# The terms of the first block of pairs move from GpSimd to VectorE, and their sum moves one group earlier on TensorE

## The chip, the core and the metric

The kernel runs on one core of one Trainium2 chip. The metric is the device time of one execution in microseconds (us). The engines of the core are TensorE (PE in the rows, with its weight loads as PEld), VectorE (DVE), ScalarE (ACT), GpSimd (POOL) and SyncE (SP, which only issues transfers here). Each runs its own list of instructions in order. They meet at counters, the semaphores: `x.wait_ge(s, n)` holds engine x until counter s has reached n, and `.then_inc(s, 1)` raises s when an instruction is done.

## The reference, cut to what matters

The program embeds 8 x 64 image patches and 8 x 128 text tokens, runs a rotating recurrence over the 192 tokens of each of 8 sequences, then a mixture of experts, linear attention and a second mixture of experts. The change lies in the recurrence:

```python
def step(h, xs):
    b_t, d_t, u_t = xs
    h_new = d_t[:, None, None] * _rodrigues(b_t, h) + u_t   # a 3x3 matrix times h, plus u_t
    return (h_new, h_new)
_, states = jax.lax.scan(step, h0, xs)                      # over T = 192 tokens
```

The state is 64 vectors of three numbers for each of the 8 sequences. In the kernel these 512 vectors lie as 128 partitions x 4 columns (`NCH`).

## The kernel before, in words

Each step's 3x3 matrix and the vector added to it form a 3x4 block, and all of them lie in one array `Mt[partition, t, column, row, 4]` in SBUF. The 192 steps are assembled in three chunks of 64 (`TCH`). Chunk 0 is made by VectorE. Chunks 1 and 2 are made by GpSimd (products, `quaternion`), TensorE (sums in PSUM, `assemble`) and ScalarE (copies from PSUM into `Mt`, `keep_diagonal`, `keep_off`). When a chunk is whole, `m_ready` goes up by one: 2 means that chunk 1 is there.

VectorE runs the scan itself. A step is `product` (matrix times state, L1276) and `total` (sum over the row, L1283), each for two halves of the columns in turn. Steps 0 to 79 go singly (`steps`). The last 112 steps go as 56 pairs (`pair_steps`), in 7 blocks of 8 pairs (`PBLK`; `PAIR0` = 80 is the first step of the first pair): the two matrices of a pair are first multiplied, and VectorE then advances two steps at once. A pair's matrix product is a sum of three terms (k = 0, 1, 2) and the second step's vector:

- GpSimd makes the terms of a block with nine multiplications of 128 elements per partition (three rows r for each k, L672). Both factors are read from `Mt` in SBUF, and the result goes to `term[b % 2]`, so that two blocks have room. From block 2 on it first waits until the sum of block b - 2 is made (`pair_mm`).
- TensorE adds them in PSUM with the identity as weights (`pair_sums`, L2049 for the terms, L2051 for the vector).
- ScalarE copies the sum to SBUF (`keep_pairs`, L924) and raises `pair_ready`, for which `pair_steps` waits.

The order around the change is written out by hand. TensorE assembles chunk 1, then chunk 2. Of chunk 2 it makes the diagonal, then three off-diagonal groups r = 0, 1, 2 (L2080 and L2085, about one PSUM bank each), with `pair_sums(0)` ahead of group r = 2. Then come `patches_back` (the patch rows of the states, L2095), `pair_sums(1)`, two transposes of the patch rows (`t_pair(2, ...)`, L1818), for which VectorE must first have added those rows to `h` (L1325, behind the first block of pairs), and then the sums of blocks 2 to 6. ScalarE copies in the same order; its copy of the first 64 states (`keep_states(1)`, L949) stands ahead of the three off-diagonal copies and waits until the product of step 64 has been made. GpSimd ends chunk 2's products (L634), makes the terms of all seven blocks, and then the odd rows of 41 pairs (L682 to L685), on which, with VectorE's own odd rows (L1340, L1344), `odd_ready` waits. TensorE's transposition of the states (L2132) waits for both, and all that follows in the program hangs on it.

Of the kernel before, what the change touches and what calls it, by code (L numbers as in the profile page):

```python
# [28 lines left out]
ALU = mybir.AluOpType  # L29
# [3 lines left out]
P = 128  # L33
# [10 lines left out]
NCH = 4  # L44
# [12 lines left out]
TCH = 64  # L57
NCHUNK = T // TCH
PBLK = (8,) * 7
PAIRS = sum(PBLK)  # L60
PAIR0 = T - 2 * PAIRS
# [30 lines left out]
def build(nc, x, out):  # L92
    ctx = ExitStack()
    with ctx:
# [3 lines left out]
        def sem(name):  # L98
            return ctx.enter_context(nc.semaphore(name))
# [107 lines left out]
        Mt = mraw.rearrange("p (t a r c) -> p t a r c", a=NCH, r=3, c=4)  # L207
# [55 lines left out]
        term = [[of_pairs(reg3, (3 * b + k) * PBLK[0], PBLK[0]) for k in range(3)] for b in range(2)]  # L263
# [84 lines left out]
        dve_self = sem("dve_self"); act_self = sem("act_self"); pool_self = sem("pool_self")  # L348
        scan_self = [sem("scan_self_a"), sem("scan_self_b")]
        ring_ready = sem("ring_ready"); hist_copied = sem("hist_copied")  # L350
        term_ready = sem("term_ready"); pair_mm = sem("pair_mm"); pair_ready = sem("pair_ready")
        odd_ready = sem("odd_ready"); odd_mult = sem("odd_mult")

        var_ready = sem("var_ready"); std_ready = sem("std_ready"); rstd_ready = sem("rstd_ready")
# [7 lines left out]
        m_ready = sem("m_ready"); cs_ready = sem("cs_ready"); w2_ready = sem("w2_ready"); rd_ready = sem("rd_ready"); neg_ready = sem("neg_ready"); twice_ready = sem("twice_ready")  # L362
# [95 lines left out]
        def dec2(c, n):  # L458

            return chunk(dec, c).unsqueeze(1).to_broadcast([P, n, NCH, TCH])  # L460

        def entries(c, sl):
            return Mf[:, sl, :, c * TCH:(c + 1) * TCH]

        def theta2(ns, eng, link, c):

# [131 lines left out]
        def _(pool):  # L598
# [61 lines left out]


            for b, n in enumerate(PBLK):
                i0 = PAIR0 + 2 * sum(PBLK[:b])
                first, second = Mt[:, i0:i0 + 2 * n:2], Mt[:, i0 + 1:i0 + 2 * n:2]
                pool.wait_ge(m_ready, (i0 + 2 * n - 1) // TCH + 1)
                if b == 0:
                    pool.wait_ge(ev_act, 12)
                if b >= 2:
                    pool.wait_ge(pair_mm, b - 1)
                for k in range(3):  # L670
                    for r in range(3):
                        ins = nc.gpsimd.tensor_tensor(term[b % 2][k][:, 0:n, :, r, :],  # L672
                                                      second[:, :, :, r, k:k + 1].to_broadcast([P, n, NCH, 4]),
                                                      first[:, :, :, k, :], ALU.mult)
                    ins.then_inc(term_ready, 1)


            for first, end in zip(ODD, ODD[1:]):
                n, i0, i1 = end - first, PAIR0 + 2 * first, PAIR0 + 2 * end
                pool.wait_ge(hist_copied, (i1 - 2 - 1) // SLOTS + 1)  # L680
                for r in range(3):
                    ins = G.tensor_tensor(podd[:, 0:n, :, r, :], Mt[:, i0:i1:2, :, r, :], hist[:, i0:i1:2], ALU.mult)  # L682
# [66 lines left out]
            for i in range(NBP):  # L749
                c = slice(3 * i, 3 * i + 3)  # L750
# [4 lines left out]
                for n, j in enumerate(trio(i)):  # L755
                    q = 3 * i + n
                    ins = nc.gpsimd.tensor_scalar(h[:, j, :], h[:, j, :], onep[:, q:q + 1], nm2[:, 0, q:q + 1],
                                                  ALU.mult, ALU.add)
# [6 lines left out]
        def _(act):  # L765
# [131 lines left out]
            n = (NJ - NPJ) * NE  # L897
# [29 lines left out]
            def keep_off(c):  # L927

                for r, (bk, sl) in enumerate(((5, slice(1, 5, 3)), (6, slice(6, 10, 3)), (4, slice(2, 9, 6)))):
                    if (c, r) == (2, 2):  # L930
                        keep_pairs(0)
                    act.wait_ge(asm_mm, 4 * (c - 1) + 2 + r)
                    nc.scalar.activation(entries(c, sl), bank[bk][:, :].rearrange("p (e a t) -> p e a t", e=2, a=NCH),
                                         ACT.Copy).then_inc(off_ev, 1)

                act.wait_ge(diag_ev, c)
                act.wait_ge(off_ev, 3 * c)
                act.sem_inc(m_ready, 1)
# [190 lines left out]
        def _(dve):  # L1129
            link = Chain(dve, dve_self)  # L1130
            V = nc.vector
# [88 lines left out]
            for c in range(3):  # L1220
                dve.wait_ge(proj_mm, c + 1)
                for hf in range(2):
                    ins = V.tensor_copy(biv[64 * hf:64 * hf + 64, c, :, 0:NPATCH],
                                        bank[UB[c]][0:64, 256 * hf:256 * hf + 256].rearrange("p (a t) -> p a t", a=NCH))
# [30 lines left out]
            for r, (minus, plus) in enumerate(((1, 4), (6, 9), (8, 2))):  # L1255
                s = (r + 2) % 3
                V.tensor_tensor(entries(0, minus), S.vv[:, r], S.qk[:, s], ALU.subtract)
                ins = V.tensor_tensor(entries(0, plus), S.vv[:, r], S.qk[:, s], ALU.add)
# [40 lines left out]
            def steps(t0, n):  # L1299

                for t in range(t0, t0 + n):
                    for half in range(2):
                        product(t, Mt[:, t], t, half)
                    if t % SLOTS == 0 and t >= 2 * SLOTS:

                        dve.wait_ge(hist_copied, t // SLOTS - 1)
                    for half in range(2):  # L1310
                        total(t + 1, Mt[:, t], t, half)
# [4 lines left out]
            steps(RECIP_AT, TCH - RECIP_AT)  # L1316
            dve.wait_ge(m_ready, 2)
            dve.wait_ge(ev_act, 12)
            steps(TCH, PAIR0 - TCH)
            pair_steps(0)  # L1320

# [13 lines left out]
            i0 = PAIR0 + 2 * NODD  # L1335
            for half in range(2):
                dve.wait_ge(scan_self[half], 2 * (PAIR0 + PAIRS) - 2)
            n = PAIRS - NODD
            for r in range(3):
                ins = V.tensor_tensor(dodd[:, :, :, r, :], Mt[:, i0:T:2, :, r, :],  # L1340
                                      ring[1][:, i0 % SLOTS - 1:SLOTS - 1:2], ALU.mult)
# [244 lines left out]
            for v in range(3):  # L1586
                ins = V.tensor_scalar(qkvw[:, v, 3 * D:3 * D + NE], qkvw[:, v, 3 * D:3 * D + NE],
                                      qkvw[:, v, WQ - 1:WQ], None, ALU.mult)
# [6 lines left out]
            for g, ab in enumerate(ACC):  # L1595

                dve.wait_ge(acc_ld[g], 16 * 2)
                for k, y in ((0, xn), (1, a1)):
                    for j in range(*ab):
                        ins = V.scalar_tensor_tensor(out=h[:, j, :], in0=y[:, j, :], scalar=gate[:, k, j:j + 1],  # L1600
                                                     in1=h[:, j, :], op0=ALU.mult, op1=ALU.add)
# [164 lines left out]
        def _(pe):  # L1766
# [13 lines left out]
            for q in range(2):  # L1780
                pe.wait_ge(ld_half[q], 16)
                for jj in range(2):
                    j = 2 * q + jj
                    for k in range(4):
                        ins = MM(bank[q][:, jj * D:(jj + 1) * D], patchT[:, k, j * P:(j + 1) * P], projT[:, k, :],
                                 start=(k == 0), stop=(k == 3))
# [4 lines left out]
            for q in range(4):  # L1791
                for jj in range(2):
                    b = 2 * q + jj
                    ins = MM(bank[4 + q][:, jj * D:(jj + 1) * D], ohl[:, b * NTXT:(b + 1) * NTXT], segt[:, :],
                             start=True, stop=True)
# [234 lines left out]
            n = (NJ - NPJ) * NE  # L2030
# [6 lines left out]
            def pair_sums(b):  # L2037

                n, i0 = PBLK[b], PAIR0 + 2 * sum(PBLK[:b])
                bk = bank[PAIR_BANK[b]][:, 0:48 * n]  # L2040
                if 1 <= b <= 4:

                    pe.wait_ge(off_ev if b != 2 else diag_ev, (0, 5, 2, 6, 4)[b])
                elif b > 4:

                    pe.wait_ge(pair_ready, b - 3)
                for k in range(3):
                    pe.wait_ge(term_ready, 3 * b + k + 1)
                    MM(bk, ident, term[b % 2][k][:, 0:n].rearrange("p i a r c -> p (i a r c)"), start=(k == 0), stop=False)  # L2049

                MM(bk.rearrange("p (i a r c) -> p i a r c", a=NCH, r=3, c=4)[:, :, :, :, 3], ident,  # L2051
                   Mt[:, i0 + 1:i0 + 2 * n:2, :, :, 3], start=False, stop=True).then_inc(pair_mm, 1)

            def assemble(c):


                S = sets[c]

                def pair_of(bk, n=2):
                    return bank[bk][:, 0:n * U].rearrange("p (e a t) -> p e a t", e=n, a=NCH)  # L2060

                if c == 1:
                    pe.wait_ge(neg_ready, 1)
                else:

                    pe.wait_ge(m_ready, c)
                pe.wait_ge(cs_ready, c + 1)
                for bk, n in ((4, 2), (7, 1)):
                    MM(pair_of(bk, n), halfI, dec2(c, n), start=True, stop=False)
                    MM(pair_of(bk, n), ident, S.cs[:, 0:1].to_broadcast([P, n, NCH, TCH]), start=False, stop=False)  # L2070
                pe.wait_ge(sqv_ready, c)
                MM(pair_of(4), ident, S.sq[:, 0:2], start=False, stop=True)
                MM(pair_of(7, 1), ident, S.sq[:, 2:3], start=False, stop=True).then_inc(asm_mm, 1)
                pe.wait_ge(vv_ready, c)
                for r, (bk, minus) in enumerate(((5, 0), (6, 0), (4, 1))):
                    if r == 2:
                        if c == 2:
                            pair_sums(0)
                        pe.wait_ge(diag_ev, c)
                    MM(pair_of(bk), ident, S.vv[:, r:r + 1].to_broadcast([P, 2, NCH, TCH]), start=True, stop=False)  # L2080
                    if r == 0:
                        pe.wait_ge(qk_ready, c)
                    s = (r + 2) % 3
                    for e in range(2):
                        ins = MM(pair_of(bk)[:, e], negI if e == minus else ident, S.qk[:, s], start=False, stop=(e == 1))  # L2085
                    ins.then_inc(asm_mm, 1)
# [337 lines left out]
```

## Time and profile before

| | |
|---|---|
| time, median of 3 runs | 471.87 us (469.59, 472.72, 471.87) |
| the profiled execution | 470.67 us, of which the span of its instructions is 468.5 us |
| busy: PE, DVE, ACT, POOL | 404.4, 295.6, 203.8, 226.0 us |
| the pairs' terms on POOL (L672) | 63 instructions, 26.1 us, from 79.7 us of the span on |

The stretch that the change touches lies between 76 and 118 us of the span. A busy share over the whole span says nothing about it: what counts is who waits for whom in that stretch.

### The profile page before, as it was taken

The numbers are of one execution on the slowest core, as the hardware profiler recorded it, in microseconds if no ns is written. First come the engines' busy times: TensorE is split into PE (matmuls) and PEld (weight loads), VectorE is DVE, ScalarE is ACT, GpSimd is POOL, SyncE is SP. The second block draws the span as 40 slices with busy tenths as digits, with TensorE's granted clock in tenths as the row PEclk, the third lists the DMA queues.
The fourth block names the chain that finished last, engine by engine and source line by source line (L and its number), as shares of the span: only waits on it lengthen the run. The fifth ranks groups of instructions, "written<-read, shape, count | busy, mean of one in ns | idle before, by whom it ended". The sixth has DMA issues, their size and how long they took to land.

```text
span 468.5 us, 10058 instructions
## 1 busy us (share of the span) xinstructions
PE 404.4 (86%) x3471; PEld 326.3 (70%) x3477; DVE 295.6 (63%) x1369; ACT 203.8 (43%) x381; POOL 226.0 (48%) x265
## 2 busy tenths in 40 slices
PE   4897858989877989888887989966999999999991
PEld 4653635646535777777755768833999999999991
DVE  2889999899783433444549437895466555665541
ACT  1179876451560211111115401645566656656550
POOL 3500489999026566666430000344455566665532
PEclk9798769999889999999979999998999999999997
DMA  8429000010042122222159999097233233332322
GB/s 255 65 50 268 18 0 3 1 34 1 16 142 64 55 68 69 66 62 69 49 178 225 216 223 198 2 135 135 57 53 62 41 63 62 62 60 44 50 25 25
DMA packets 39074, 38.30 MB, mean 82 GB/s; under 512 B 7546, under 2 KB 36206, under 8 KB 39026
## 3 DMA queue, kind: packets, MB, share of 16 engines
q1 hardware_dynamic: 27510, 22.15, 22.1%
q0 software_dynamic: 9312, 14.03, 14.8%
q10 hardware_dynamic: 2204, 1.49, 1.2%
q8 instruction: 28, 0.46, 0.4%
q14 instruction: 20, 0.16, 0.1%
HBM read 27.29 MB, written 10.37 MB: 80 GB/s over the span
## 4 chain that ended last, share of the span: by engine, by line
PE 54%; DMA 12%; DVE 10%; ACT 8%; issue 6%; POOL 5%; another core or an unknown queue 4%; POOLq 0%; ACTq 0%; DVEq 0%
PE bank L1914 11%; PE bank L1948 10%; DMA out<-a,idxs 5%; PE bank L1900 4%; PE bank L1941 4%; POOL reg L672 3%; DMA xn_rows<-gate 2%; PE bank L2006 2%; ACT xn L801 2%; PE bank L1877 2%; PE bank L2172 2%; DMA reg<-xn_rows,idxs 2%; PE bank L1923 1%; DVE st L1154 1%
## 5 line engine op out<-in xcount | busy, mean ns | idle before, releaser
L703 POOL DMA_INDIRECT reg<-xn_rows,idxs x62 | 60.8, 981 | 31.1 <-issue 17.2
L1914 PE MATMUL bank<-reg,xT 64*128 64x128 f32 x1116 | 75.1, 275 | 0.8 <-issue 0.5
L723 POOL DMA_INDIRECT out<-a,idxs x31 | 50.1, 1615 | 49.3 <-DMA out<-a,idxs 38.8
L1948 PE MATMUL bank<-reg 64*128 64x192 f32 x744 | 71.3, 323 | 1.1 <-DVE a L1545 1.1
L1914 PEld LDWEIGHTS bank<-reg,xT 64*128 64x128 f32 x1116 | 70.8, 188 | 1.2 <-issue 0.7
L1948 PEld LDWEIGHTS bank<-reg 64*128 64x128 f32 x744 | 65.4, 187 | 1.3 <-issue 1.3
L1021 ACT ACTIVATE reg<-reg 128x1152 f32 x31 | 36.1, 1163 | 29.8 <-PE bank L1948 29.8
L1544 DVE TENSOR_SCALAR a<-bank,gs 128x192 f32<-128x192 f32 x31 | 13.0, 418 | 54.2 <-PE bank L1948 54.2
L1000 ACT ACTIVATE reg<-bank 128x288 f32<-128x288 f32 x31 | 12.6, 410 | 78.2 <-PE bank L1900 40.6
L711 POOL DMA_INDIRECT expert_rows<-a,idx x31 | 30.6, 986 | 26.0 <-DVE a L1542 19.9
L1900 PE MATMUL bank<-reg,xTs 96*128 (+1 forms) x124 | 35.8, 410 | 6.5 <-DVE xTs L1508 6.5
L1542 DVE COPY a<-bank 128x192 f32<-128x192 f32 x31 | 11.0, 354 | 40.2 <-remote 14.1
L1773 PE MATMUL bank<-con 128*128 128x512 bf16 x136 | 35.2, 417 | 0.7 <-issue 0.5
L1941 PE MATMUL bank<-reg 96*128 x186 | 35.2, 325 | 0.0
L1941 PEld LDWEIGHTS bank<-reg 96*128 96x128 f32 x186 | 31.6, 189 | 3.2 <-issue 0.2
L1518 DVE TENSOR_SCALAR reg<-bank,gb 128x128 f32<-128x128 f32 x93 | 32.3, 403 | 0.0
L1900 PEld LDWEIGHTS bank<-reg,xTs 96*128 96x128 f32 (+1 forms) x124 | 21.1, 190 | 11.3 <-issue 8.0
L752 POOL TENSOR_SCALAR onep<-rs 128x3 f32<-128x3 f32 x4 | 0.9, 228 | 56.2 <-DVE nm L1166 56.2
L2006 PE MATMUL bank<-xT,wst 96*128 96x512 f32 (+1 forms) x48 | 25.0, 677 | 3.3 <-ACT xT L851 2.4
L1773 PEld LDWEIGHTS bank<-con 128*128 128x128 bf16 x142 | 15.0, 109 | 18.3 <-issue 6.3
L672 POOL TENSOR_TENSOR reg<-reg 128x128 f32<-128x128 f32 x63 | 26.1, 455 | 0.8 <-PE bank L2051 0.8
L1004 ACT ACTIVATE reg<-bank 128x384 f32<-128x384 f32 x31 | 15.2, 490 | 23.9 <-PE bank L1914 19.6
(356 smaller groups left out, 825.7 us busy)
## 6 DMA issues: line engine op xcount, KB each, us to landing
reg<-in_w2b SPq DMA_DIRECT2D x8, 576.0 KB, 10.9
reg<-in_w1b SPq DMA_DIRECT2D x8, 288.0 KB, 11.3
reg<-in_w1a SPq DMA_DIRECT2D x8, 216.0 KB
reg<-in_w2a SPq DMA_DIRECT2D x8, 216.0 KB
xn_rows<-xn SPq DMA_DIRECT2D x4, 384.0 KB, 2.8
reg<-in_w1b SPq DMA_DIRECT2D x8, 192.0 KB, 8.7
xn_rows<-xn SPq DMA_DIRECT2D x1, 1152.0 KB, 8.6
out<-h SPq DMA_DIRECT2D x1, 1152.0 KB, 12.3
```

The lines of the kernel that those rows point to most:

```text
L672: ins = nc.gpsimd.tensor_tensor(term[b % 2][k][:, 0:n, :, r, :], second[:, :, :, r, k:k + 1].to_broadcast([P, n, NCH, 4]), first[:, :, :, ...
L703: pool.indirect_dma_start(xs[:, i % RING, 0:(D, D2)[l]], None, xd[l], bass.IndirectOffsetOnAxis(ap=idxs[:, i:i + 1], axis=0)).then_inc(xs_ ...
L711: pool.indirect_dma_start(ybuf, bass.IndirectOffsetOnAxis(ap=idx2[:, i:i + 1], axis=0), ys[:, i % YRING, :], None).then_inc(scat[i % YRING ...
L723: pool.indirect_dma_start(out, bass.IndirectOffsetOnAxis(ap=idxs[:, i:i + 1], axis=0), ys[:, i % YRING, :], None, compute_op=ALU.add).then ...
L1021: nc.scalar.activation(w2r[:, p, :], w2b.rearrange("p e c n -> p (e c n)")[:, bass.ds(e * W2R, W2R)], ACT.Copy).then_inc(w2r_act, 1)
L1518: ins = V.tensor_scalar(dst[:, k], src[:, :, 64 * k:64 * k + 64], gb2[:, 0, k:k + 1], gb2[:, 1, k:k + 1], ALU.mult, ALU.add)
L1773: MM(bank[bk][:, :], con[:, 0:P // 2].bitcast(BF16), con[:, 0:2 * P].bitcast(BF16), start=True, stop=True)
L1900: ins = MM(bank[2 + p][:, 0:hid], xTs[0:r, p, k, :], w1v[0:r, bass.ds(e * (NK * hid) + k * hid, hid)], start=(k == 0), stop=(k == NK - 1))
L1914: ins = MM(bank[2 + 2 * p + a][:, c * P:(c + 1) * P], w1r[rs, p, col:col + hc], xT64[rs, p, k, :], start=(c == 0 and k == 0), stop=(c == n ...
L1941: ins = MM(bank[6 + p][:, 0:D], hTs[0:r, p, c * P:(c + 1) * P], w2v[0:r, bass.ds(e * (nhc * D) + c * D, D)], start=(c == 0), stop=(c == nh ...
L1948: ins = MM(bank[6 + a][:, 0:D], hT2[rs, p, c * P:(c + 1) * P], w2r[rs, p, c * D:(c + 1) * D], start=(c == 0), stop=(c == nhc - 1))
L2006: ins = MM(bank[UB[u]][:, :], wst[0:r, k, cc, :], xT[0:r, k, 512 * g:512 * g + 512], start=(k == 0), stop=(k == NK - 1))
```

## The change: what it does

- The nine multiplications of block 0 leave GpSimd's list and stand in VectorE's, between the last step of chunk 0 and the first of the 16 single steps of chunk 1 (steps 64 to 79). Both engines use one function, `pair_terms`. VectorE waits there for chunk 1 (`m_ready` 2), as it did at this place before.
- The terms of block 0 get a counter of their own, `term0_ready`; GpSimd's `term_ready` counts from block 1 on.
- TensorE's `pair_sums(0)` moves from ahead of the third off-diagonal group of chunk 2 to ahead of the second, and ScalarE's `keep_pairs(0)` likewise.

```diff
+        def pair_terms(ns, b, signal):
+            n, i0 = PBLK[b], PAIR0 + 2 * sum(PBLK[:b])
+            first, second = Mt[:, i0:i0 + 2 * n:2], Mt[:, i0 + 1:i0 + 2 * n:2]
+            for k in range(3):
+                for r in range(3):
+                    ins = ns.tensor_tensor(term[b % 2][k][:, 0:n, :, r, :],
+                                           second[:, :, :, r, k:k + 1].to_broadcast([P, n, NCH, 4]),
+                                           first[:, :, :, k, :], ALU.mult)
+                ins.then_inc(signal, 1)
...
                 if b == 0:
                     pool.wait_ge(ev_act, 12)
+                    continue
+                pool.wait_ge(m_ready, (PAIR0 + 2 * sum(PBLK[:b + 1]) - 1) // TCH + 1)
                 if b >= 2:
                     pool.wait_ge(pair_mm, b - 1)
...
+                pair_terms(nc.gpsimd, b, term_ready)
...
-                    if (c, r) == (2, 2):
+                    if (c, r) == (2, 1):
                         keep_pairs(0)
...
             dve.wait_ge(m_ready, 2)
             dve.wait_ge(ev_act, 12)
+            pair_terms(V, 0, term0_ready)
             steps(TCH, PAIR0 - TCH)
             pair_steps(0)
...
+                    if (c, r) == (2, 1):
+                        pair_sums(0)
                     if r == 2:
-                        if c == 2:
-                            pair_sums(0)
                         pe.wait_ge(diag_ev, c)
```

VectorE where chunk 0 ends, before (L1276 is `product`, L1283 `total`; "a" and "b" are the two halves of the columns):

```order
L1283 TENSOR_REDUCE bank<-reg 128x2x3 [waits scan_self_a]
L1283 TENSOR_REDUCE bank<-reg 128x2x3 [waits scan_self_b]
L1276 TENSOR_TENSOR reg<-reg,bank 128x6x3 [waits scan_self_a,ev_act,m_ready]
L1276 TENSOR_TENSOR reg<-reg,bank 128x6x3 [waits scan_self_b]
L1283 TENSOR_REDUCE bank<-reg 128x2x3 [waits scan_self_a,hist_copied]
```

And in the changed kernel, where `product` is L1281, `total` L1288 and the line of `pair_terms` L471:

```order
L1288 TENSOR_REDUCE bank<-reg 128x2x3 [waits scan_self_a]
L1288 TENSOR_REDUCE bank<-reg 128x2x3 [waits scan_self_b]
L471 TENSOR_TENSOR reg<-reg 128x32x4 [waits ev_act,m_ready]
L471 TENSOR_TENSOR reg<-reg 128x32x4 x8
L1281 TENSOR_TENSOR reg<-reg,bank 128x6x3 [waits scan_self_a]
L1281 TENSOR_TENSOR reg<-reg,bank 128x6x3 [waits scan_self_b]
L1288 TENSOR_REDUCE bank<-reg 128x2x3 [waits scan_self_a,hist_copied]
```

Nine multiplications, both of whose factors lie in SBUF, now stand between the last sum of chunk 0 and the first product of chunk 1, and have taken over its wait for chunk 1.

TensorE in chunk 2, from behind group r = 0 to `patches_back`, before (L2080 and L2085 are a group, L2049 and L2051 `pair_sums`, L2095 `patches_back`):

```order
L2080 MATMUL bank<-reg,con 128x512
L2085 MATMUL bank<-reg 128x256
L2085 MATMUL bank<-reg,con 128x256
L2049 MATMUL bank<-reg,con 128x384 [waits term_ready] x3
L2051 MATMUL bank<-reg,con 128x96
L2080 MATMUL bank<-reg,con 128x512 [waits diag_ev]
L2085 MATMUL bank<-reg,con 128x256
L2085 MATMUL bank<-reg 128x256
L2095 MATMUL bank<-con,reg 64x128 [waits hist_copied,pair_ready]
```

And in the changed kernel (a group is L2089 and L2094, `pair_sums` L2058 and L2060, `patches_back` L2104):

```order
L2058 MATMUL bank<-reg,con 128x384 [waits term0_ready] x3
L2060 MATMUL bank<-reg,con 128x96
L2089 MATMUL bank<-reg,con 128x512
L2094 MATMUL bank<-reg 128x256
L2094 MATMUL bank<-reg,con 128x256
L2089 MATMUL bank<-reg,con 128x512 [waits diag_ev]
L2094 MATMUL bank<-reg,con 128x256
L2094 MATMUL bank<-reg 128x256
L2104 MATMUL bank<-con,reg 64x128 [waits hist_copied,pair_ready]
```

The sum of block 0 has moved ahead of one group, and waits for VectorE instead of GpSimd; nothing else on TensorE has moved.

## Rows read from the trace of the kernel before

**Rows 1.** The chain of waits, 58 to 150 us: start, length, what

```profile
91.21 0.35 PE bank L2051 x2
91.69 3.07 POOL reg L672 x8
...
117.55 4.13 PE bank L2132 x18
```

**Rows 2.** The timeline of POOL, 60 to 190 us: start, length, instruction, idle before

```profile
77.92 1.81 POOL L634 TENSOR_TENSOR reg<-reg 128x768 f32<-128x768 f32 x1
79.69 11.20 POOL L672 TENSOR_TENSOR reg<-reg 128x128 f32<-128x128 f32 x27
91.69 14.89 POOL L672 TENSOR_TENSOR reg<-reg 128x128 f32<-128x128 f32 x36 [0.81 <-PE bank L2051]
106.53 1.49 POOL L682 TENSOR_TENSOR reg<-reg 128x128 f32<-128x128 f32 x3
```

**Rows 3.** The timeline of DVE, 40 to 140 us

```profile
78.42 0.26 DVE L1276 TENSOR_TENSOR reg<-reg,bank 128x18 f32<-128x18 f32 x2
...
86.45 0.26 DVE L1276 TENSOR_TENSOR a<-a,bank 128x18 f32<-128x18 f32 x2 [1.04 <-ACT a L924]
...
89.84 1.27 DVE L1325 TENSOR_TENSOR h<-h,bank 128x384 f32<-128x384 f32 x2
```

**Rows 4.** The timeline of PE, 55 to 135 us

```profile
81.72 1.02 PE L2080 MATMUL bank<-reg,con 128*128 128x512 f32 x2
...
83.44 2.10 PE L2049 MATMUL bank<-reg,con 128*128 128x384 f32 x6
...
94.20 0.51 PE L2051 MATMUL bank<-reg,con 128*128 128x96 f32 x2
```

**Rows 5.** The timeline of ACT, 45 to 150 us

```profile
81.50 0.65 ACT L949 ACTIVATE reg<-bank 128x512 f32<-128x512 f32 x1
...
85.92 0.49 ACT L924 ACTIVATE a<-bank 128x384 f32<-128x384 f32 x1 [1.22 <-PE bank L2051]
```

**Rows 6.** The timeline of DVE, 92.5 to 126 us: its own odd rows

```profile
114.38 1.02 DVE L1340 TENSOR_TENSOR reg<-reg,bank 128x240 f32<-128x240 f32 x3
```

**Rows 7.** The timeline of DVE and POOL, 115 to 126 us

```profile
115.44 0.90 DVE L1344 TENSOR_REDUCE reg<-reg 128x180 f32<-128x720 f32 x1
...
115.89 0.87 POOL L684 TENSOR_TENSOR reg<-reg 128x408 f32<-128x408 f32 x1
116.26 0.54 DVE L1366 TENSOR_TENSOR corr<-rsum,mv 128x32 f32<-128x32 f32 x1
116.83 0.56 POOL L685 TENSOR_TENSOR reg<-reg 128x204 f32<-128x204 f32 x1
...
117.06 0.37 DVE L1369 TENSOR_TENSOR lgs<-lgs,rstd 128x32 f32<-128x32 f32 x1
...
125.44 0.22 DVE L1366 TENSOR_TENSOR corr<-rsum,mv 128x64 f32<-128x64 f32 x1
```

**Rows 8.** The timeline of POOL and of DVE, 304.2 to 306 us

```profile
304.29 1.49 POOL L757 TENSOR_SCALAR h<-h,onep,nm 128x192 f32<-128x192 f32 x3 [1.31 <-ACT xn L860]
...
304.46 0.36 DVE L1705 TENSOR_TENSOR lgs<-lgs,rs 128x24 f32<-128x24 f32 x1
304.86 0.20 DVE L1706 TENSOR_TENSOR lgs<-lgs,rsum 128x24 f32<-128x24 f32 x1
...
305.52 0.29 DVE L1705 TENSOR_TENSOR lgs<-lgs,rs 128x24 f32<-128x24 f32 x1
```

**Rows 9.** PE's timeline at two pauses, then stretches (busy by engine, PEclk, DMA, GB/s)

```profile
38.34 12.28 PE L2006 MATMUL bank<-xT,wst 96*128 96x512 f32 x24 [2.42 <-ACT xT L851]
...
76.06 1.10 PE L2069 MATMUL bank<-reg 128*128 128x512 f32 x2 [1.75 <-ACT reg L905]
...
38.30:42.00 3.70, 3.66 (x5) 1.49 (x6) 3.67 (x6) 3.59 (x7) 0.00 (x0) 0.62 1.11 262
...
76.00:80.00 4.00, 3.94 (x12) 2.39 (x13) 3.93 (x38) 0.80 (x1) 4.00 (x4) 1.00 0.01 2
```

More of the change, by code:

```diff
@@ L350, in build @@
         ring_ready = sem("ring_ready"); hist_copied = sem("hist_copied")
-        term_ready = sem("term_ready"); pair_mm = sem("pair_mm"); pair_ready = sem("pair_ready")
+        term_ready = sem("term_ready"); term0_ready = sem("term0_ready"); pair_mm = sem("pair_mm"); pair_ready = sem("pair_ready")
         odd_ready = sem("odd_ready"); odd_mult = sem("odd_mult")
@@ L662, in _ @@
             for b, n in enumerate(PBLK):
-                i0 = PAIR0 + 2 * sum(PBLK[:b])
-                first, second = Mt[:, i0:i0 + 2 * n:2], Mt[:, i0 + 1:i0 + 2 * n:2]
-                pool.wait_ge(m_ready, (i0 + 2 * n - 1) // TCH + 1)
                 if b == 0:
                     pool.wait_ge(ev_act, 12)
+                    continue
+                pool.wait_ge(m_ready, (PAIR0 + 2 * sum(PBLK[:b + 1]) - 1) // TCH + 1)
                 if b >= 2:
                     pool.wait_ge(pair_mm, b - 1)
[L670 to L675, printed above, removed]
+                pair_terms(nc.gpsimd, b, term_ready)
             for first, end in zip(ODD, ODD[1:]):
@@ L2047, in pair_sums @@
                 for k in range(3):
-                    pe.wait_ge(term_ready, 3 * b + k + 1)
+                    if b == 0:
+                        pe.wait_ge(term0_ready, k + 1)
+                    else:
+                        pe.wait_ge(term_ready, 3 * (b - 1) + k + 1)
                     MM(bk, ident, term[b % 2][k][:, 0:n].rearrange("p i a r c -> p (i a r c)"), start=(k == 0), stop=False)
```

## The prediction, made before the changed kernel ran

> **What bounds the kernel now.** I read the chain of waits first and then the timeline of each engine in the stretch around it. From 76.06 us TensorE has no pause worth naming until the sum of block 1 ends at 91.56 (91.21 + 0.35 in the chain). GpSimd has waited 0.81 us for just that sum, because block 3's terms go where block 1's lay [rows 1, 2]. From 91.69 on GpSimd is the chain: 36 terms until 106.53, then its odd rows without a pause, the last of them from 116.83 to 117.39, and TensorE's L2132 starts behind it at 117.55 [rows 1, 2, 7]. VectorE is a close second: its odd rows end at 115.44 + 0.90 = 116.34, 1.05 us ahead of GpSimd's [rows 7]. Between 78.42 and 86.45 it makes the 16 single steps and waits 1.04 us for block 0's pairs, so the steps themselves take 86.45 - 1.04 - 78.42 = 6.99 us [rows 3]. So two nearly equal chains run into the meeting at L2132, and a time is saved only if both get shorter.
>
> **What the change removes.** GpSimd loses nine instructions of 11.20 / 27 = 0.415 us each, 3.7 us [rows 2]. This is worth nothing by itself: what holds block 3 is TensorE's sum of block 1 at 91.56, and TensorE's list up to there is as long as before. With block 1 made from 79.69 on, GpSimd waits in front of block 2 for block 0's sum, and in front of block 3 as before. The 1.04 us that VectorE waits for block 0's pairs goes too: in its new place that sum could start where the second off-diagonal group starts now, at 81.72 + 0.16 or so, and end 1.7 us sooner than the present 85.89, so ScalarE's copy, which now starts at 85.92, would be done before VectorE asks for it [rows 4, 5].
>
> **What it adds: nine multiplications on VectorE's chain.** The trace has no such instruction on VectorE. The nearest row is L1340, which also multiplies runs of four numbers out of `Mt`, but with one factor in PSUM: 1.02 / 3 = 0.34 us for 240 elements [rows 6]. For 128 elements this gives between 0.18 (in proportion) and 0.34 (no smaller at all); I take 0.2, since small multiplications in the same trace take 0.2 [rows 8]. Nine of them are 1.8 us, if nothing stands in their way.
>
> Something does. Three pairs of rows show VectorE and GpSimd getting in each other's way when VectorE reads both factors from SBUF. L1366 with 32 elements takes 0.54 us and ends at 116.80; GpSimd's L684 ended at 116.76. The same line takes 0.22 us for 64 elements when GpSimd is idle. L1369 takes 0.37 and ends at 117.43; GpSimd's L685 ended at 117.39 [rows 7]. L1705 takes 0.29 and ends at 305.81, with GpSimd's third L757 ending at 305.78; its earlier copy takes 0.36, across the end of the first L757 [rows 8]. So such an instruction waits for the GpSimd instruction under way and ends some 0.04 us after it. L1706 between two of these takes an ordinary 0.20, and the three L757 together are not longer for it [rows 8]: a short one fits in between GpSimd's instructions.
>
> In the changed kernel VectorE comes to its terms at 78.4. GpSimd is then in L634 (77.92 to 79.73), goes straight on with block 1 at 79.69, and all of these read SBUF [rows 2, 3]. My forecast is one VectorE term at the end of each GpSimd instruction. The first ends at about 79.73 + 0.04 + 0.1 (for 128 elements instead of 24 to 32) = 79.85, the other eight follow at GpSimd's pace of 0.415, so the ninth ends at T = 83.2.
>
> **From T to the end.** VectorE starts block 0's pairs at T + 6.99 and has added the patch rows 4.66 us later (as from 86.45 to 89.84 + 1.27 = 91.11) [rows 3], at T + 11.65. TensorE reaches block 0's sum at 81.9, gets the last term at T and ends it at about T + 1.2 (2.10 / 3 = 0.70 us for the last term, 0.35 for the vector, and a signal) [rows 1, 4], a little later than it could. From there to the end of block 1's sum is 91.56 - 85.89 = 5.67 us and the one group that has moved behind it, 1.7: T + 8.6. Then TensorE must wait for the patch rows until T + 11.75. Before, they were there at 91.11 and it came at 91.56. The two transposes and the sum of block 2 then take 94.71 - 91.56 = 3.15 us [rows 1, 4]: T + 14.9. On that sum hangs GpSimd's block 4, since it uses block 2's room. Before, block 4 started when block 3 was done, at 91.69 + 9 x 0.414 = 95.41 [rows 2]; now it starts at T + 15.0. Nothing of GpSimd's list behind it has a pause, so the end moves by T + 15.0 - 95.41 = T - 80.4: with T = 83.2 by 2.8 us. VectorE's own end moves by 83.2 + 6.99 - 86.45 = 3.7, to 120.1, and GpSimd's to 120.2.
>
> One cost comes on top. TensorE now pauses for about 3.15 us (T + 8.6 to T + 11.75). After a pause of 2.42 us its granted clock was 0.62 on average over the next 3.7 us, which is 2.8 us at 1.2 GHz, and after one of 1.75 us it was 1.00 [rows 9]. The new pause is longer than both, so I expect the transposes and the sum behind it to start at 1.2 GHz: 2.8 us at half speed do the work of 1.4, so the 3.15 us become about 4.55. All of it goes to block 4. The end moves by 2.8 + 1.4 = 4.2 us. VectorE feels little of this: while block 2's sum is made it has statistics and block 1's eight steps to do, and its end, 0.1 us ahead of GpSimd's without the slow clock, has 1.5 us of room with it.
>
> What is moved besides has cover. `keep_states(1)` on ScalarE waits for the product of step 64, now at about T + 0.25 instead of 78.7, with ScalarE at that instruction from 81.50 [rows 5]. Queued behind it are the three off-diagonal copies and `keep_pairs(0)`, all of which wait for TensorE's later sums anyway; the first of their users is block 1's sum at T + 6, five copies and waits on, so I cost this at nothing, and at 0.5 us if that cover fails. GpSimd's odd rows wait for copies of states, which follow VectorE's steps and move with them. SP has no part in this stretch.
>
> **The rivals.**
> Full alternation: each GpSimd instruction in turn waits for VectorE's, so that a pair costs 0.415 + 0.2. Then T = 79.85 + 8 x 0.615 = 84.8 (if VectorE comes last in every case, 79.69 + 9 x 0.615 = 85.2), and the end moves by 4.4 to 4.8, with the slow clock by 5.8 to 6.2. For it: L1366 waited to the very end of L684. Against it: L757 did not get longer [rows 7, 8]. The Trainium skill, page "SBUF — State Buffer", section "Who interferes with whom", says that a VectorE instruction with two SBUF inputs contends with a GpSimd instruction that reads SBUF, and that whoever issues first has the shared pair for the whole instruction while the other fully blocks. By that rule it is this rival; the trace agrees as far as VectorE's side goes (0.54 against 0.22 us) and has no GpSimd multiplication caught behind such a VectorE instruction.
>
> VectorE gets ahead: several terms go through between two GpSimd instructions, once L634 is over. T = 79.7 + 9 x 0.2 = 81.5, TensorE's sum is on time, its pause is about 1.6 us and its clock stays up: the end moves by 1.1 us.
>
> No hindrance, and no loss: T = 78.4 + 1.85 = 80.25. VectorE's end moves by 80.25 + 6.99 - 86.45 = 0.8 to 117.1, still ahead of GpSimd's 117.39, and block 4 starts at 95.41 as now: 0.0 us. It decides up to T = 80.4, that is with terms of at most 0.22 us each. Against it stand the three blocked rows [rows 7, 8]. I see no mechanism that makes the kernel faster: TensorE's list up to 91.56, which starts GpSimd's last run, stays as long.
>
> Clock stays up in the forecast's case: 2.8 us.
>
> **How the numbers follow.** The profiled execution took 470.67 us, 1.20 less than the median of the runs and inside their range; against it the sum is 470.67 + 4.2 = 474.9. All four times have a mean of 471.2, so I predict 471.2 + 4.2 = 475.4. Chances: the forecast 0.33, the same without the slow clock 0.17, full alternation 0.23, VectorE ahead 0.14, no hindrance 0.10, anything else 0.03. The low end, 471.5, leaves out most of the no-hindrance case and keeps VectorE ahead (472.3); the high end, 477.6, takes in alternation with the slow clock (477.0 to 477.4). About 1% (4.7 us) is what a measurement of this kernel can tell from no change. Above it lie most of alternation (0.2), a part of the forecast's case, which stands only 0.5 us below it (0.12), and half of the rest: 0.34. Faster by over 1%: 0.02.
>
> **What would show it right or wrong.** In the changed profile: the nine L471 on VectorE start near 78.4 with the first blocked to about 79.8, and end at 83.2 (T); 80.3, 81.5 or 85 speak for the rivals. The pairs of block 0 start without a wait on ScalarE at T + 7. TensorE pauses 3 us for the patch rows in front of `t_pair`, where there was no wait, and L1824 and L2058 behind it run at half speed or not. GpSimd waits for the sum of block 2 in front of block 4, and L2132's successor starts about 4 us later than 117.55. The prediction is wrong if the terms don't hinder each other, or if what follows L2132 takes up or adds more than 1 us.

## The result, and the profile after

The changed kernel took 475.96 us (median of 11 runs, 472.41 to 479.58), the kernel before 470.19 beside it. The ratio is 1.0111 with a 95% interval of 1.0074 to 1.0148: slower by 5.2 us (3.5 to 7.0). Every ratio here leaves out the slow executions, those over 1.5% above the fastest of their kernel, and the medians don't, so the two need not agree: these medians lie 5.8 us apart. The forecast was 475.4, or 4.2 us more. The ratio lies just above the 1% bound, and its interval reaches to both sides of it.

The times of the stretch are compared from one point that both kernels have: the start of GpSimd's last product of chunk 2 (L634 before, 77.92 us; L645 now, 78.10). Below it is called the origin.

VectorE in the changed kernel, where chunk 0 ends and where block 0's pairs begin (timeline: start, length, instruction):

```profile
78.18 5.58 DVE L471 TENSOR_TENSOR reg<-reg 128x128 f32<-128x128 f32 x9
83.69 0.24 DVE L1281 TENSOR_TENSOR reg<-reg,bank 128x18 f32<-128x18 f32 x2
...
90.68 0.26 DVE L1281 TENSOR_TENSOR a<-a,bank 128x18 f32<-128x18 f32 x2
```

The source view of that line gives the shortest, the median and the longest of the instructions in ns, for each engine:

```profile
L471 POOL TENSOR_TENSOR reg<-reg x54: 446/466/507, 79.9 to 111.3; 128x128 f32<-128x128 f32 x54
L471 DVE TENSOR_TENSOR reg<-reg x9: 533/541/1876, 78.2 to 83.2; 128x128 f32<-128x128 f32 x9
```

The first of the nine takes 1.88 us, until L645 is over; the others last 0.53 to 0.54 each and overlap, so that one ends every 0.46 us, and the ninth ends at T = 78.18 + 5.58 = 83.76. GpSimd over the same stretch and on:

```profile
78.10 1.81 POOL L645 TENSOR_TENSOR reg<-reg 128x768 f32<-128x768 f32 x1
79.87 4.21 POOL L471 TENSOR_TENSOR reg<-reg 128x128 f32<-128x128 f32 x9
85.22 3.75 POOL L471 TENSOR_TENSOR reg<-reg 128x128 f32<-128x128 f32 x9 [1.14 <-PE bank L2060]
92.59 3.75 POOL L471 TENSOR_TENSOR reg<-reg 128x128 f32<-128x128 f32 x9 [3.62 <-PE bank L2060]
100.56 3.76 POOL L471 TENSOR_TENSOR reg<-reg 128x128 f32<-128x128 f32 x9 [4.21 <-PE bank L2060]
```

Block 1, beside VectorE's nine, takes 4.21 / 9 = 0.468 us a term; blocks 2 and 3, alone, 3.75 / 9 = 0.417. Before, 36 terms ran from 91.69 on without a pause [rows 2]; now GpSimd waits 3.62 us ahead of block 3 and 4.21 ahead of block 4, each time for a sum on TensorE. TensorE, from block 0's last terms to the matmul of the states (L2132 before, L2141 now):

```profile
83.82 0.91 PE L2058 MATMUL bank<-reg,con 128*128 128x384 f32 x2 [0.42 <-DVE reg L471]
...
91.95 0.50 PE L2060 MATMUL bank<-reg,con 128*128 128x96 f32 x2
95.41 1.94 PE L1824 MATMUL bank<-con,h 128*96 128x128 f32 x8 [2.96 <-DVEq L1334]
97.15 2.93 PE L2058 MATMUL bank<-reg,con 128*128 128x384 f32 x6
99.91 0.51 PE L2060 MATMUL bank<-reg,con 128*128 128x96 f32 x2
...
122.76 4.82 PE L2141 MATMUL bank<-reg 128*128 128x144 f32 x24 [1.00 <-issue]
```

Block 1's sum ends at 92.45, and then TensorE stands still for 2.96 us, until the patch rows are added; L1824 is `t_pair`. Transposes and sum then last from 95.41 to 100.42, 5.0 us, where they took 3.15. The windows view (length, busy time of PE, PEld, DVE, ACT, POOL, then PEclk, DMA, GB/s) shows why:

```profile
91.60:95.30 3.70, 0.85 (x4) 0.38 (x2) 3.70 (x26) 0.49 (x1) 2.71 (x7) 1.00 0.01 2
95.40:98.80 3.40, 3.39 (x11) 2.69 (x12) 3.30 (x26) 1.98 (x3) 0.95 (x3) 0.50 0.00 0
98.80:102.00 3.20, 3.20 (x12) 1.99 (x11) 2.73 (x27) 2.26 (x9) 1.44 (x4) 1.00 0.00 0
```

The granted clock was 0.50 for all of the 3.4 us behind the pause, that is 1.2 GHz, and back at 1.00 behind them. The chain of waits (start, length, what) now runs through VectorE up to the patch rows, then TensorE, then GpSimd's block 4:

```profile
78.18 5.58 DVE reg L471 x9
...
94.16 1.15 DVE h L1331 x2
95.41 1.94 PE bank L1824 x8
97.36 2.72 PE bank L2058 x6
100.07 0.36 PE bank L2060 x2
100.56 2.19 POOL reg L471 x6
```

The matmul of the states starts 5.2 us later than before [rows 1], 5.0 from the origin. That is as much as the difference that the ratio gives. The profiled execution was a long one, 477.84 us with a span of 475.9, against 470.67 and 468.5. The 2 us that this is more come behind the stretch: GpSimd's first gather was issued 5.17 us later than before, its first expert scatter 7.22, after TensorE had waited for that gather and gone on at half clock:

```profile
151.03 1.09 PE L1883 MATMUL bank<-con,reg 128*96 128x128 f32 x4 [3.08 <-DMA reg<-xn_rows,idxs]
...
152.00:156.00 4.00, 3.82 (x10) 2.71 (x10) 0.99 (x3) 0.41 (x1) 2.57 (x3) 0.50 0.27 74
```

The median lies 1.9 us below this execution, so these 2 us are not part of what is explained here. Nor do they need a late stretch: from the first gather's issue to the first scatter it takes 14.3 to 14.9 us in the traces of this kernel, of the factor in PSUM and of the sum moved alone (both below), and 12.4 to 12.9 in the seven others.

### The profile page after: what moved, and what is told of

It is laid out like the page before. It is cut to its first block, busy times and chain, and to the rows that moved or that the text cites. A ratio compares the mean times of both kernels' runs of the same rounds, so it can differ in the third digit from the quotient of the medians.

```text
span 475.9 us, 10058 instructions
## 1 busy us (share of the span) xinstructions
PE 410.6 (86%) x3471; PEld 330.4 (69%) x3477; DVE 301.0 (63%) x1378; ACT 204.1 (43%) x381; POOL 221.9 (47%) x256
## 4 chain that ended last, share of the span: by engine, by line
PE 33%; DMA 29%; DVE 21%; issue 8%; ACT 3%; POOL 3%; another core or an unknown queue 2%; POOLq 1%; SPq 0%; ACTq 0%; DVEq 0%
DMA out<-a,idxs 21%; PE bank L1906 7%; PE bank L1947 5%; DVE bank L1288 4%; DVE reg L1281 3%; DMA xn_rows<-gate 2%; POOL reg L471 2%; PE bank L1883 2%; DMA a<-expert_rows 2%; PE bank L1920 2%; PE bank L2012 2%; PE bank L1929 2%; PE bank L2181 2%; DMA reg<-xn_rows,idxs 1%
## 5 line engine op out<-in xcount | busy, mean ns | idle before, releaser
L1920 PE MATMUL bank<-reg,xT 64*128 64x128 f32 x1116 | 69.9, 275 | 0.3 <-DVE reg L1524 0.3
L1954 PE MATMUL bank<-reg 64*128 64x192 f32 x744 | 66.5, 323 | 1.1 <-DVE a L1551 1.1
L1920 PEld LDWEIGHTS bank<-reg,xT 64*128 64x128 f32 x1116 | 65.8, 188 | 1.0 <-issue 0.6
L1954 PEld LDWEIGHTS bank<-reg 64*128 64x128 f32 x744 | 60.6, 187 | 1.3 <-issue 1.3
L1906 PE MATMUL bank<-reg,xTs 96*128 (+1 forms) x124 | 38.7, 436 | 5.2 <-DVE xTs L1514 3.8
L1779 PE MATMUL bank<-con 128*128 128x512 bf16 x136 | 36.5, 429 | 0.7 <-issue 0.5
L1947 PE MATMUL bank<-reg 96*128 x186 | 36.3, 332 | 0.3 <-issue 0.3
L1906 PEld LDWEIGHTS bank<-reg,xTs 96*128 96x128 f32 (+1 forms) x124 | 22.4, 201 | 10.6 <-issue 6.7
L1779 PEld LDWEIGHTS bank<-con 128*128 128x128 bf16 x142 | 15.4, 112 | 19.3 <-issue 8.0
L471 POOL TENSOR_TENSOR reg<-reg 128x128 f32<-128x128 f32 x54 | 22.9, 470 | 9.0 <-PE bank L2060 9.0
```

The costliest lines, as they stand in the source:

```text
L471: ins = ns.tensor_tensor(term[b % 2][k][:, 0:n, :, r, :], second[:, :, :, r, k:k + 1].to_broadcast([P, n, NCH, 4]), first[:, :, :, k, :], ...
L1779: MM(bank[bk][:, :], con[:, 0:P // 2].bitcast(BF16), con[:, 0:2 * P].bitcast(BF16), start=True, stop=True)
L1906: ins = MM(bank[2 + p][:, 0:hid], xTs[0:r, p, k, :], w1v[0:r, bass.ds(e * (NK * hid) + k * hid, hid)], start=(k == 0), stop=(k == NK - 1))
L1920: ins = MM(bank[2 + 2 * p + a][:, c * P:(c + 1) * P], w1r[rs, p, col:col + hc], xT64[rs, p, k, :], start=(c == 0 and k == 0), stop=(c == n ...
L1947: ins = MM(bank[6 + p][:, 0:D], hTs[0:r, p, c * P:(c + 1) * P], w2v[0:r, bass.ds(e * (nhc * D) + c * D, D)], start=(c == 0), stop=(c == nh ...
L1954: ins = MM(bank[6 + a][:, 0:D], hT2[rs, p, c * P:(c + 1) * P], w2r[rs, p, c * D:(c + 1) * D], start=(c == 0), stop=(c == nhc - 1))
```

## The experiments

**GpSimd held back.** Block 1's terms on GpSimd wait until VectorE has made its nine.

```diff
                 pool.wait_ge(m_ready, (PAIR0 + 2 * sum(PBLK[:b + 1]) - 1) // TCH + 1)
+                if b == 1:
+                    pool.wait_ge(term0_ready, 3)
                 if b >= 2:
```

> The changed kernel, but GpSimd starts block 1's terms only when VectorE has made all nine of block 0 (it waits for term0_ready 3). Hindrance theory: only GpSimd's L645 still stands in the way, until about 79.9 us; then the nine terms take 0.2 us each, T = 81.7 instead of 83.8; GpSimd's block 1 is done by 85.5, long before TensorE wants it at 90; TensorE's pause ahead of the transposes shrinks from 2.96 to about 1.7 us and its clock stays up; the states' matmul (L2132 of the kernel before, at 117.55) starts at about 118.9. Time: before + 1.2 us, ratio to before 1.003. Rival, a term is slow by itself on VectorE (0.47 us each through its strided operands): T = 84.1 and the time stays that of the changed kernel, before + 5 us, ratio 1.011.

Measured: 470.79 us against 468.86, ratio 1.0029 (0.9999 to 1.0059). The matmul of the states starts 1.14 us later from the origin. VectorE and GpSimd (timelines):

```profile
78.17 3.58 DVE L471 TENSOR_TENSOR reg<-reg 128x128 f32<-128x128 f32 x9
...
78.33 1.86 POOL L645 TENSOR_TENSOR reg<-reg 128x768 f32<-128x768 f32 x1
81.92 7.50 POOL L471 TENSOR_TENSOR reg<-reg 128x128 f32<-128x128 f32 x18 [1.73 <-DVE reg L471]
...
93.41 1.08 PE L1826 MATMUL bank<-con,h 128*96 128x128 f32 x8 [1.44 <-DVEq L1336]
```

Behind L645 the nine are through in 1.6 us: from the origin, T comes 3.42 us later instead of 5.66. Although GpSimd stands still for 1.73 us, most of the loss is gone. TensorE's pause ahead of `t_pair` (L1826 here) is 1.44 us, and its clock behind it stays at 1.00 (windows up to 98.8). So the nine instructions are not slow by themselves; they are slow beside GpSimd's.

**One factor in PSUM.** VectorE's terms of block 0 read one factor from the ring of states in PSUM. The terms are then not those of the reference, and neither are the states behind them, so this kernel shows what the place of a factor costs and is no version to use.

```diff
-                                           first[:, :, :, k, :], ALU.mult)
+                                           ring[1][:, 0:n] if b == 0 else first[:, :, :, k, :], ALU.mult)
```

> The changed kernel, but VectorE's nine multiplications take one factor from the ring of states in PSUM (same runs of four numbers, same count) instead of from SBUF; block 0's terms are then not those of the reference, and the states behind them are others too. GpSimd is not held. Hindrance theory: with one factor in SBUF nothing blocks, the nine start at 78.2 and take about 0.2 us each, T = 80.1, GpSimd's L645 and block 1 take 1.81 and 3.75 us as without neighbours; VectorE's end lies under GpSimd's; the states' matmul starts at 117.5 to 117.9. Time: before + 0 to 0.4 us, ratio 1.000 to 1.001. Rival, slow by their operands' strides: T = 82 or later, before + 2 us or more. Rival, hindrance through something else than the second SBUF factor: T stays near 83.8.

Measured: 470.09 us, ratio 1.0009 (0.9977 to 1.0041). VectorE and GpSimd (timelines):

```profile
78.60 1.86 DVE L471 TENSOR_TENSOR reg<-reg,bank 128x128 f32<-128x128 f32 x9
...
78.81 1.82 POOL L645 TENSOR_TENSOR reg<-reg 128x768 f32<-128x768 f32 x1
80.59 3.76 POOL L471 TENSOR_TENSOR reg<-reg 128x128 f32<-128x128 f32 x9
```

The nine take 1.86 us, so 0.207 from one to the next where it was 0.46, nearly all of it beside GpSimd's L645, and GpSimd's block 1 takes its ordinary 3.76. With that `t_pair` waits for nothing, block 3 and block 4 run without a break, and the matmul of the states starts 0.08 us later from the origin. So the hindrance comes with both factors in SBUF and is gone with one in PSUM.

**TensorE kept busy in its pause.** `keep_busy(13, 7)` issues 13 bf16 matmuls of constants into bank 7. Nobody reads their result; the wait ahead of them is the one that block 2's sum has for this bank.

```diff
             pair_sums(1)
+            pe.wait_ge(diag_ev, 2)
+            keep_busy(13, 7)
             t_pair(2, 0)
```

> The changed kernel with 13 idle matmuls (2.8 us, nothing uses their result) on TensorE between the sum of block 1 and the wait for the patch rows. Clock theory: the transposes and the sum of block 2 take 3.15 us instead of 5.0, GpSimd's block 4 starts at 98.7 instead of 100.6, and the states' matmul at about 120.9 instead of 122.8: the time falls by 1.8 us against the changed kernel, ratio to before 1.007. Rival, the slow clock is covered, since VectorE's own lateness (its odd rows end at 120.7) would set the end anyway: the matmul starts above 122 and the ratio stays at 1.011.

Measured: 471.69 us, ratio 1.0060 (1.0017 to 1.0104); the matmul of the states starts at 120.49, 3.38 later from the origin instead of 5.03. TensorE (timeline, L1779 is `keep_busy` and L2143 the matmul of the states; then a window of it):

```profile
91.66 2.99 PE L1779 MATMUL bank<-con 128*128 128x512 bf16 x13
94.83 1.08 PE L1824 MATMUL bank<-con,h 128*96 128x128 f32 x8 [0.18 <-DVEq L1334]
95.74 2.10 PE L2058 MATMUL bank<-reg,con 128*128 128x384 f32 x6
...
120.49 3.18 PE L2143 MATMUL bank<-reg 128*128 128x144 f32 x24 [0.96 <-POOLq L691]
...
95.40:98.80 3.40, 3.40 (x16) 2.34 (x15) 3.35 (x30) 3.15 (x5) 0.81 (x3) 1.00 0.00 0
```

T is as late as in the changed kernel (5.66 from the origin) and the patch rows come no sooner, but the eight transposes take 1.08 us instead of 1.94 and the six multiplications 2.10 instead of 2.93. The slow clock is a term of its own, and the pause makes it.

**The transposes put behind block 2's sum**, so that TensorE has that sum to make while the patch rows come.

```diff
             pair_sums(1)
+            pair_sums(2)
             t_pair(2, 0)
             t_pair(2, 1)
-            for b in range(2, len(PBLK)):
+            for b in range(3, len(PBLK)):
```

> The changed kernel with the sum of block 2 ahead of the two transposes of the patch rows on TensorE, so that this sum no longer waits for VectorE. Theory of the in-order wait: the sum of block 2 ends at 94.9, GpSimd's block 4 starts without a pause at 96.4 and its odd rows end at 118.3; VectorE's lateness (T = 83.8) stays, its odd rows end at 120.7, and now set the end: states' matmul at 120.9, before + 3.3 us, ratio 1.007. Rival, GpSimd is late through the terms themselves (its own block 1 stretched, or blocks 3 to 6 hindered): its odd rows end at 121 or later, and the ratio stays at 1.011.

Measured: 476.05 us (4 runs), ratio 1.0135 (1.0075 to 1.0196). The stretch went as expected, and the time did not. GpSimd has 36 terms without a break again and its odd rows end at 118.20; VectorE's end, at 120.29, now sets the matmul of the states, 2.79 us later from the origin (VectorE's last odd row is L1350 here, the matmul L2142):

```profile
119.38 0.91 DVE L1350 TENSOR_REDUCE reg<-reg 128x180 f32<-128x720 f32 x1
...
120.39 5.38 PE L2142 MATMUL bank<-reg 128*128 128x144 f32 x24 [2.97 <-DVE reg L1350]
...
120.40:126.00 5.60, 5.60 (x26) 5.38 (x27) 3.25 (x22) 2.25 (x4) 0.00 (x0) 0.60 0.00 1
```

The pause has moved: TensorE, done with its router work sooner, now waits 2.97 us here, and the 24 matmuls behind it run at a granted clock of 0.60.

**The same with that second pause filled** by 18 instead of 5 constant matmuls behind the router's logits.

```diff
             logits()
-            keep_busy(5, 7)
+            keep_busy(18, 7)
```

> The kernel with the transposes later, and 18 instead of 5 idle matmuls in front of the states' matmul, where TensorE paused 2.97 us. Clock theory for its high time (1.0135 instead of 1.007): the states' matmuls take 3.2 us instead of 5.4, the rest as there; ratio 1.008 to 1.010. Rival, the time above the 2.9 us of this stretch comes from elsewhere: ratio stays at 1.0135 although the matmuls take 3.2 us.

Measured: 471.95 us, ratio 1.0055 (1.0011 to 1.0099). The stretch is as long as in the last kernel (2.79 us from the origin), the pause is 0.21 us and the matmuls take 3.18 instead of 5.38 us:

```profile
115.81 4.04 PE L1779 MATMUL bank<-con 128*128 128x512 bf16 x18
120.07 3.18 PE L2142 MATMUL bank<-reg 128*128 128x144 f32 x24 [0.21 <-DVE reg L1350]
```

The two ratios lie 0.8% apart, 3.8 us, where 1.008 to 1.010 was expected of this kernel: 2.2 us of that are in this row; the rest lies within the two intervals.

**Both: GpSimd held, transposes behind block 2's sum** (the edits of the first and the fourth experiment together).

> Both mends of the changed kernel together: GpSimd starts block 1 behind VectorE's nine terms, and the sum of block 2 stands ahead of the two transposes. Hindrance theory: T = 81.8 as when GpSimd was held alone; GpSimd's block 4 no longer waits, its odd rows end at 117.9; VectorE's end at 118.5, so VectorE sets the states' matmul, at 118.6 (1.0 us later than in the kernel before; 0.5 sooner than with GpSimd held alone). Time: before + 1 us plus what a slower clock behind a pause of some 1.5 us costs, ratio 1.002 to 1.005. Rival, the sums and not VectorE's terms hold the end: the matmul at 117.6 and ratio 1.000.

Measured: 471.19 us against 470.25, ratio 1.0060 (1.0022 to 1.0099), where 1.002 to 1.005 was expected; the matmul of the states 0.64 us later from the origin, where 1.0 was expected, started by VectorE's end (TensorE's timeline):

```profile
118.82 3.18 PE L2144 MATMUL bank<-reg 128*128 128x144 f32 x24 [1.54 <-DVE reg L1352]
```

The profiled execution has a span of 468.7, 0.2 above that of before. Its rows show no place for the 2.8 us of the ratio; the two medians differ by 0.9 us only.

**The sum's new place alone.** In the kernel before, only `pair_sums(0)` and `keep_pairs(0)` are moved ahead of group r = 1; the terms stay on GpSimd.

```diff
-                    if (c, r) == (2, 2):
+                    if (c, r) == (2, 1):
                         keep_pairs(0)
```

```diff
+                    if (c, r) == (2, 1):
+                        pair_sums(0)
                     if r == 2:
-                        if c == 2:
-                            pair_sums(0)
```

> The kernel before with one half of the change: the sum of block 0 ahead of the second off-diagonal group on TensorE, its copy likewise on ScalarE, the terms still on GpSimd. Theory: TensorE waits for GpSimd's ninth term (83.4) and ends the sum at 84.6; block 1's sum ends at 92.0 instead of 91.6 and GpSimd's last run starts 0.4 us later; VectorE's wait of 1.04 us for block 0's pairs is gone, so the patch rows are there at 90.1 and TensorE doesn't pause. States' matmul at 117.9; time: before + 0.4 us, ratio 1.000 to 1.002. Rival, the moved sum itself is what costs in the changed kernel: matmul at 119 or later and ratio 1.005 or more.

Measured: 472.88 us, ratio 1.0049 (1.0008 to 1.0090). TensorE and GpSimd (timelines):

```profile
83.06 0.91 PE L2049 MATMUL bank<-reg,con 128*128 128x384 f32 x2 [0.30 <-POOL reg L672]
...
91.85 14.89 POOL L672 TENSOR_TENSOR reg<-reg 128x128 f32<-128x128 f32 x36 [1.41 <-PE bank L2051]
```

TensorE comes to the last terms 0.30 us before GpSimd has made them, block 1's sum is later by that and GpSimd's wait for it is 1.41 instead of 0.81 us. VectorE's wait of 1.04 us for the pairs is gone, and this is worth nothing: the matmul of the states starts 0.64 us later from the origin. The stretch bears out that this part of the change has no gain in it; the ratio is higher than I expected, though its interval reaches down to 1.0008.

**The kernel before with its own short pause filled**: `keep_busy(9, 7)` instead of 5 ahead of the matmul of the states.

> The kernel before with 9 instead of 5 idle matmuls in front of the states' matmul, which fill the pause of 0.94 us. Clock theory: the states' matmuls take 3.2 us in every run instead of 4.85 in the profiled one; since that kernel has the faster figure in some of its runs too, the median falls by 0 to 1.7 us, ratio 0.997 to 1.000. Rival, so short a pause does nothing and the clock there is set by the thin matmuls ahead of it: the matmuls still take 4.6 to 4.9 us, ratio 1.000.

Measured: 469.35 us (12 runs), ratio 0.9988 (0.9954 to 1.0021). The 24 matmuls of the states take 3.18 instead of 4.85 us, without a pause ahead of them (no run shows that the kernel before has the faster figure at times; its one trace has 4.85):

```profile
117.94 3.18 PE L2132 MATMUL bank<-reg 128*128 128x144 f32 x24
```

A gain in the time can't be told from none. No kernel of these beats the one before for certain.

All of them in one table; times in us, from the origin where it says so, of the 24 matmuls the pause ahead and the length. The ratios rest on several runs of each kernel, the other columns on the one that was profiled.

| kernel | T from origin | states' matmul against before, from origin | pause | length | ratio |
|---|---|---|---|---|---|
| before | none | 0 | 0.94 | 4.85 | 1 |
| changed | 5.66 | +5.03 | 1.00 | 4.82 | 1.0111 |
| GpSimd held | 3.42 | +1.14 | 0.96 | 4.61 | 1.0029 |
| factor in PSUM | 1.65 | +0.08 | 0.96 | 3.18 | 1.0009 |
| pause filled | 5.66 | +3.38 | 0.96 | 3.18 | 1.0060 |
| transposes later | 5.66 | +2.79 | 2.97 | 5.38 | 1.0135 |
| later, filled | 5.65 | +2.79 | 0.21 | 3.18 | 1.0055 |
| held and later | 3.44 | +0.64 | 1.54 | 3.18 | 1.0060 |
| sum moved alone | none | +0.64 | 0.99 | 4.60 | 1.0049 |
| before, filled | none | +0.03 | 0 | 3.18 | 0.9988 |

## Why the prediction came out as it did

The mechanism was the one forecast, and two terms of its sum were too small, by 0.85 us together: the pace of the hindered terms, which sets T, and the slow clock.

**The terms on VectorE** were forecast to be hindered, with one VectorE term to each GpSimd term. They are: held back or with one factor in PSUM, the same nine take 1.6 or 1.86 us. What missed is the pace. I took GpSimd's 0.415 us as untouched and got T = 83.2, 5.28 from the origin; the pair of terms takes 0.468, and T is 5.66, so 0.4 us later. GpSimd gives way too, but by 0.05 us a term and not by the whole VectorE instruction: the rival of full alternation would have been 0.417 + 0.207 = 0.62 a pair. By the rule of the Trainium skill (page "SBUF — State Buffer", section "Who interferes with whom"), that the one who comes second fully blocks for the other's whole instruction, it would have been this rival; 0.468 differs from that, and the measurement decides. The first of the nine, which sat out all of L645, does agree with it.

**From T on** the working held. VectorE began block 0's pairs at T + 6.92 (forecast 6.99) and without a wait; block 1's sum ended at T + 8.69 (8.6); the patch rows were added at T + 11.55 (11.65); TensorE paused 2.96 us (3.15). `keep_states(1)` on ScalarE waited until T + 0.26 and nobody waited for what stood behind it. That GpSimd loses nine instructions was worth nothing, as said: it waited 9.0 us for sums on TensorE in their place.

**The slow clock** came, and was mis-sized. I took 2.8 us at 1.2 GHz, and so 1.4 us, from a row with a mean of 0.62 over 3.7 us [rows 9]. Here the clock was 0.50 over the whole 3.4 us: 5.0 instead of 3.15 us for transposes and sum, 1.85 us. The kernel that keeps TensorE busy in the pause shows 1.65 of them gone (5.03 - 3.38).

**The sum**: 4.2 + 0.4 (T) + 0.45 (clock) = 5.05, and the matmul of the states is 5.03 late. Behind it nothing took up the loss, as the profile before had let expect. The prediction named as a sign of being wrong that what follows adds more than 1 us: the profiled execution did add some 2 us there, while the ratio, at 5.2 us, leaves nothing over. The two sizes carry the result over the 1% bound, which the forecast had put 0.5 us above itself: within 1%, to which I gave 0.64, is not where the ratio fell, though its interval, from 1.0074 on, doesn't exclude it.

**The rivals**: no hindrance (0.0) is what the factor in PSUM gives, +0.08; VectorE ahead (1.1) is what holding GpSimd gives, +1.14; the clock staying up (2.8) is nearly what filling the pause gives, 3.38, which is 2.8 with T 0.4 us later and a rest of 0.2.

What stays open: the kernels whose stretch is longer by only 0.64 us have ratios of 1.0049 and 1.0060, some 2 us more than the rows account for. The 1.67 us that shorter matmuls of the states save in five kernels do reach the first gather, which is issued 22.4 us behind the start of these matmuls instead of 23.8 to 24.6, but they can't be seen in the ratios. Behind the gather the traces differ by more than that: besides the 2 us up to the first scatter, from there to the end one takes 310.5 us and another 315.9. With one trace of each kernel, these runs don't tell what of it belongs to the kernel and what to the execution.

## What to carry over

An idle engine is no free place for work whose two factors both lie in SBUF, as long as GpSimd streams from SBUF beside it: here nine multiplications went from 1.9 to 5.6 us, and of 5 us of loss, one factor in PSUM (with other results) undid all, and letting GpSimd wait 1.7 us all but 1.1 us. Follow the moved work to the engine that waits for it last, and price a pause of the length seen here, 3 us, twice: once as waiting, once as the clock behind it. Behind pauses of 1 to 1.5 us the clock stayed up in some kernels and fell in others. When a pause is removed, look for where the order puts it next.

## What the runs showed that was not expected

Two streams that hinder each other end up at 0.468 us a pair, between GpSimd's own pace (0.417) and one after the other (0.62). In four kernels T is 5.65 to 5.66 us from the origin, though VectorE came to its terms from 0.03 to 1.43 us behind it: as long as it comes while L645 runs, GpSimd's list sets the pace, and when VectorE arrives doesn't matter.

The 24 matmuls of the states take 3.18 us in some kernels and 4.6 to 4.85 in others behind the same pause of about 1 us; with the pause filled they take 3.18, behind 1.54 us of pause 3.18 as well, behind 2.97 us 5.38. Over them the granted clock was 0.67 in the kernel before and 1.00 with the factor in PSUM. Why the short pause goes either way stays open.
